# Attend, the o transposes, the feed-forward chunks and ScalarE's copies in another order

**Profiler page.** How to read it: one execution, slowest core, us unless ns; L and a number is a source line. 1 busy time by engine, 2 the same in 40 slices (tenths; PEclk the granted TensorE clock), 3 DMA queues, 4 the chain that set the end, 5 groups by cost and what they waited for, 6 DMA issues and landing times.

```text
span 3523.5 us, 159255 instructions
## 1 busy us (share of the span) xinstructions
PE 3241.9 (92%) x64656; PEld 2539.0 (72%) x64656; DVE 2816.8 (80%) x6588; ACT 2640.4 (75%) x4953; POOL 2878.6 (82%) x2552
## 2 busy tenths in 40 slices
PE   3899999999998999999999999999999999999968
PEld 2677777777777777777777777777777777777735
DVE  7787888878788877888887788888788887887746
ACT  4687777777787778777877778787777777788635
POOL 4998888888888888898888889888888888898600
PEclk9999999999999999999999999999999999999989
DMA  3122322222232222232222222222232222222201
GB/s 88 51 63 67 82 74 60 71 65 63 79 80 52 78 66 63 73 83 58 75 65 64 70 78 70 55 72 63 66 81 75 62 69 64 64 74 63 70 18 39
DMA packets 170000, 235.44 MB, mean 67 GB/s; under 512 B 44486, under 2 KB 65476, under 8 KB 169284
## 3 DMA queue, kind: packets, MB, share of 16 engines
q1 hardware_dynamic: 169284, 225.30, 24.4%
HBM read 21.75 MB, written 2.10 MB: 7 GB/s over the span
## 4 chain that ended last, share of the span: by engine, by line
PE 54%; DVE 19%; issue 14%; ACT 11%; POOL 2%; ACTq 0%; DVEq 0%; DMA 0%; POOLq 0%
PE ps L464 12%; PE ps L471 11%; PE ps L586 8%; PE ps L510 7%; PE ps L549 4%; PE ps L489 4%; PE ps L522 4%; DVE t L923 3%; DVE smax L1108 3%; ACT qk L703 3%; DVE roots L949 2%; DVE dsub L1112 2%; DVE gate L1014 2%; ACT L729 2%; DVE bst L878 1%
## 5 line engine op out<-in xcount | busy, mean ns | idle before, releaser
L1196 POOL TENSOR_TENSOR qk<-qk,rot 128x512 f32<-128x512 f32 x768 | 989.5, 1288 | 135.1 <-DVE t L923 131.5
L1199 POOL TENSOR_TENSOR qk<-qk,t 128x512 f32<-128x512 f32 x768 | 985.6, 1283 | 69.3 <-DVE t L923 9.5
L923 DVE TENSOR_TENSOR t<-ps,rot 128x512 f32<-128x512 f32 x768 | 527.6, 687 | 392.7 <-ACT qk L703 382.3
L1209 POOL TENSOR_TENSOR qk<-qk,roots 128x512 f32<-128x512 f32 x768 | 791.8, 1052 | 6.6 <-DVE roots L995 6.6
L764 ACT ACTIVATE pT<-ps 128x512 f32<-128x512 f32 x384 | 229.9, 599 | 549.6 <-PE ps L471 549.6
L464 PE MATMUL ps<-wqkv_hi,xh 128*128 128x512 f32 x1152 | 567.7, 493 | 59.9 <-ACT qT L738 44.3
L932 DVE TENSOR_REDUCE roots<-sq 128x8 f32<-128x512 f32 x768 | 521.7, 679 | 0.0
L706 ACT ACTIVATE sq<-qk 128x512 f32<-128x512 f32 x768 | 485.1, 632 | 24.4
L703 ACT ACTIVATE qk<-ps 128x512 f32<-128x512 f32 x768 | 456.7, 595 | 61.6 <-PE ps L464 61.5
L471 PE MATMUL ps<-ident,qk 128*128 128x128 f32 x3072 | 462.7, 274 | 14.8 <-POOL qk L1209 11.9
L471 PEld LDWEIGHTS ps<-ident,qk 128*128 128x128 f32 x3072 | 380.1, 141 | 129.6 <-POOL qk L1209 16.6
(11 more groups left out here) (117 smaller groups left out, 6027.5 us busy)
## 6 DMA issues: line engine op xcount, KB each, us to landing
vw<-v_sb SPq DMA_DIRECT2D x1152, 128.0 KB
vw<-v_sb SPq DMA_DIRECT2D x768, 64.0 KB, 2.1
wqkv_raw<-L_ffn_Wqkv SPq DMA_DIRECT2D x36, 256.0 KB, 3.4
qk<-L_attn_X SPq DMA_DIRECT2D x16, 256.0 KB, 2.8
wo_sb<-L_ffn_Wo SPq DMA_DIRECT2D x6, 512.0 KB, 4.2
out<-t SPq DMA_DIRECT2D x8, 256.0 KB, 2.3
w_raw<-L_ffn_W SPq DMA_DIRECT2D x6, 341.0 KB, 3.1
w_sb<-L_ffn_W SPq DMA_DIRECT2D x12, 57.0 KB
```

What stands on the lines that cost most here:

```text
L923: nc.vector.tensor_tensor(t2[:, s, kind, :].rearrange("p (h a d) -> p h a d", a=2, d=DH // 2), x, sin, ALU.mult).then_inc(rotated, 1)
L1196: nc.gpsimd.tensor_tensor(x, x, cos, ALU.mult).then_inc(cos_done, 1)
L1199: nc.gpsimd.tensor_tensor(y, y, t2[:, s, kind, :], ALU.add).then_inc(summed, 1)
L1209: nc.gpsimd.tensor_tensor(x, x, r, ALU.mult).then_inc(normed, 1)
```

**Old kernel.**

- median of 3 runs: 3523.86 us (3520.87 to 3531.17)
- the profiled execution's own time: 3525.28 us
- its span in the profile: 3523.5 us
- TensorE (PE) busy: 3241.9 us, 92%
- GpSimd (POOL) busy: 2878.6 us, 82%
- VectorE (DVE) busy: 2816.8 us, 80%
- ScalarE (ACT) busy: 2640.4 us, 75%
- chain that ended last: PE 54%, DVE 19%, issue 14%, ACT 11%, POOL 2%

**Task.**

```python
# DIM 128, DEPTH 6, HEADS 16, DIM_HEAD 64, WINDOW 32, DIM_INNER 341
def attn_layer(x, Wqkv, qs, ksc, Wo):
    q, k, v = jnp.split(x @ Wqkv, 3, -1)          # to (b, 16, n, 64) each
    q = l2norm(q) * qs
    k = l2norm(k) * ksc
    q = q * cos * scale + rotate_half(q) * sin * scale
    k = k * cos / scale + rotate_half(k) * sin / scale
    out = local_attention(q, k, v)                # each 32 queries see 64 keys, softmax
    return out.transpose(0, 2, 1, 3).reshape(b, n, 1024) @ Wo

def ffn_layer(x, g, bln, W1, b1, W2, b2):
    xn = (x - mu) / jnp.sqrt(var + 1e-05) * g + bln
    a, gate = jnp.split(xn @ W1 + b1, 2, -1)      # 341 columns each
    return a * jax.nn.gelu(gate, approximate=False) @ W2 + b2

for i in range(6):
    x = attn_layer(shift_tokens(x), ...) + x
    x = ffn_layer(shift_tokens(x), ...) + x
```

**Change tried.** On TensorE attend moves from behind the k transposes to behind the output projection or the first feed-forward chunk, and the o transposes move from the end of a unit to the top of the next one (O_LAG 11); o_sb gets two buffers. On VectorE the o_sb product moves behind the second rotary step and its sum of squares. On ScalarE the oT copy moves behind the exponential at the top of the unit; the k half of `square` moves ahead of the gate and pT copies, and within `square` the Square comes first, read from PSUM, and then the copy; Gelu moves from the end of unit 1 to the middle of unit 4; the layer norm copy to xn_hi moves to unit 7. The feed-forward chunks sit in units 1, 1, 3 (gate) and 5, 5, 7 (a), and the down projection at the second place of unit 7. Waits follow these places. The diff leaves out the moved loads of one layer's parameters and, where a block moves, its text at the old place.

```diff
--- before.py
+++ after.py
@@ -50,7 +50,7 @@
 SQRT_MAGIC = float(0x5F3759DF)
 NEWTON = 11
 MASKED = -1e30
-V_LAG, M_LAG, T_LAG, P_LAG, A_LAG, O_LAG, WO_LAG = 2, 6, 7, 9, 10, 10, 12
+V_LAG, M_LAG, T_LAG, P_LAG, A_LAG, O_LAG, WO_LAG = 2, 6, 7, 9, 10, 11, 12
 ROUND, GROUP = 14, 4
 HEADS_W, ROUND_W = 69, 75
@@ -103,7 +103,7 @@
         v_sb = sb("v_sb", [128, 4, 2, 512])
         vw = sb("vw", [128, 2, 4, 512])
-        o_sb = sb("o_sb", [128, 512])
+        o_sb = sb("o_sb", [128, 2, 512])
         oT = sb("oT", [128, 2, 8, 128])
         xt = sb("xt", [128, TILES, 128])
@@ -224,10 +224,10 @@
         T_USES = []
         for n in range(UPB):
-            T_USES += [("q", n), ("k", n)]
+            T_USES += [("o", n), ("q", n), ("k", n)]
             if n == LN_AT:
                 T_USES.append(("ln", n))
-            T_USES += [("p", n), ("v", n), ("o", n)]
+            T_USES += [("p", n), ("v", n)]
             if n == LNB_AT:
                 T_USES.append(("lnb", n))
@@ -253,8 +253,8 @@
             wait(e, T_COPIED[k2], done)
 
-        GATE_AT = {(1, 0): (1, 3), (1, 1): (2, 3), (7, 1): (0, 2)}
-        A_AT = {(3, 0): 0, (3, 1): 1, (5, 0): 2}
+        GATE_AT = {(1, 0): (0, 3), (1, 1): (1, 3), (3, 0): (2, 3)}
+        A_AT = {(5, 0): 0, (5, 1): 1, (7, 0): 2}
 
         def gate_chunk(g, n, place):
@@ -527,7 +527,7 @@
                 if c is not None:
                     if c == 0:
-                        if b == 2 and layer is not None:
+                        if b == 3 and layer is not None:
                             pe.wait_ge(w1_lo_ready, layer + 1)
                         wait(pe, xnl_ready, i + 1)
@@ -540,7 +540,7 @@
                     wait(pe, res1, res1_until(g, n))
                     ffn_chunk(0, W1B, c, FROWS[c])
-                if n == 7 and place == 0 and live(g - 3, BODIES):
+                if n == 7 and place == 1 and live(g - 3, BODIES):
                     if b == 3:
                         pe.wait_ge(ffp_in, (layer + 1) * 64)
@@ -552,6 +552,9 @@
                 for n in range(UPB):
                     now, ffn = live(unit(g, n, 0), NUNITS), live(g - 2, BODIES)
+                    if live(unit(g, n, O_LAG), NUNITS):
+                        wait(pe, o_copied, unit(g, n, O_LAG) + 1)
+                        transposes(g, "o", n, o_sb[:, slot(n, O_LAG, 2), :], to)
                     if now:
                         if n % 2 == 0:
@@ -564,8 +567,6 @@
                         wait(pe, normed, 2 * unit(g, n, T_LAG) + 2)
                         transposes(g, "k", n, qk[:, slot(n, T_LAG, RING), 1, :], tk)
-                    if live(unit(g, n, A_LAG), NUNITS):
-                        attend(g, n)
                     if n == LN_AT and ffn:
 
@@ -575,10 +576,12 @@
                         wait(pe, co, 2 * T + 2)
                         wait(pe, res1, T)
-                        if n in (0, 2):
-                            wait(pe, gate_copied, (g - 3) * NFC + {0: 1, 2: 3}[n])
+                        if n == 0:
+                            wait(pe, res2, g - 3)
+                        elif n == 6:
+                            wait(pe, hid_done, (g - 3) * NFC + 2)
                         else:
-                            wait(pe, hid_done, (g - 3) * NFC + {4: 2, 6: 3}[n])
+                            wait(pe, gate_copied, (g - 3) * NFC + n // 2 + 1)
                         if b == 1 and n == 4 and layer is not None:
                             pe.wait_ge(wo_in, (layer + 1) * 16)
@@ -586,14 +589,13 @@
                         m.then_inc(wo_done, 1)
                     feed_forward(g, b, layer, n, 0)
+                    if live(unit(g, n, A_LAG), NUNITS):
+                        attend(g, n)
                     if live(unit(g, n, P_LAG), NUNITS):
                         wait(pe, expd, unit(g, n, P_LAG) + 1)
                     if live(unit(g, n, V_LAG), NUNITS):
                         project(g, b, layer, n, 2)
-                    if live(unit(g, n, O_LAG), NUNITS):
-                        wait(pe, o_copied, unit(g, n, O_LAG) + 1)
-                        transposes(g, "o", n, o_sb[:, :], to)
                     if n == LNB_AT and ffn:
                         wait(pe, xt_normed, g - 1)
@@ -698,12 +700,11 @@
                 u = unit(g, n, 0)
                 act.wait_ge(projected, 2 * u + kind + 1)
-                y = qk[:, slot(n, 0, RING), kind, :]
+                wait(act, reduced, 2 * u + kind - 1)
+                x = ps[:, P_BANK[kind], :]
+                nc.scalar.activation(sq[:, kind, :], x, ACT.Square).then_inc(squared, 1)
                 wait(act, tk if kind else tq, u - RING + 1)
-                nc.scalar.activation(y, ps[:, P_BANK[kind], :], ACT.Copy).then_inc(qk_copied, 1)
-                act.wait_ge(qk_copied, 2 * u + kind + 1)
-                wait(act, reduced, 2 * u + kind - 1)
-                nc.scalar.activation(sq[:, kind, :], y, ACT.Square).then_inc(squared, 1)
+                nc.scalar.activation(qk[:, slot(n, 0, RING), kind, :], x, ACT.Copy).then_inc(qk_copied, 1)
 
             def gate_copy(g, b, layer, n, place):
@@ -727,6 +728,13 @@
                         act.wait_ge(subbed, u + 1)
                         nc.scalar.activation(dsub[:, s, :], dsub[:, s, :], ACT.Exp, scale=8.0).then_inc(expd, 1)
+                    if live(unit(g, n, O_LAG), NUNITS):
+                        u, h = unit(g, n, O_LAG), half(n, O_LAG)
+                        act.wait_ge(to, u + 1)
+                        if h == 0:
+                            wait(act, wo_done, u // 2 - 1)
+                        nc.scalar.activation(oT[:, u // 2 % 2, 4 * h:4 * h + 4, :].rearrange("p a b -> p (a b)"),
+                                             ps[:, t_bank("o", n), :], ACT.Copy).then_inc(co, 1)
                     if layer is not None and b == 0 and n == 0:
                         high_weights(layer, 1, (0, 1))
@@ -744,6 +752,11 @@
                             nc.scalar.activation(kT[:, h, :, 0:WIN], src[:, :, 128 - WIN:], ACT.Copy)
                         nc.scalar.activation(kT[:, h, :, WIN + t % 2 * 128:WIN + t % 2 * 128 + 128], src, ACT.Copy).then_inc(ck, 1)
+                    if now:
+                        square(g, n, 1)
+                    if n == 4 and live(g - 3, BODIES):
+                        act.wait_ge(gate_copied, (g - 2) * NFC)
+                        nc.scalar.activation(gate[:, :, :].rearrange("p a b -> p (a b)"), gate[:, :, :].rearrange("p a b -> p (a b)"), ACT.Gelu).then_inc(gelu_done, 1)
                     if layer is not None and layer + 1 < DEPTH and b == BATCH - 1 and n == UPB - 1:
                         act.wait_ge(raw_in, layer * 96 + 192)
@@ -762,8 +775,6 @@
                         wait(act, attended, u - 1)
                         nc.scalar.activation(pT[:, s, :, :].rearrange("p a b -> p (a b)"), ps[:, t_bank("p", n), :], ACT.Copy).then_inc(cp, 1)
-                    if now:
-                        square(g, n, 1)
                     if live(unit(g, n, V_LAG), NUNITS):
                         u, par = unit(g, n, V_LAG), half(n, V_LAG)
@@ -783,26 +794,17 @@
                             act.wait_ge(lnp_in, (layer + 1) * 32)
                         act.wait_ge(tlb, g - 1)
+                        nc.scalar.activation(xn, ps[:, t_bank("lnb", n), :], ACT.Identity, bias=lnb_sb[:, 0:1], scale=lng_sb[:, 0:1]).then_inc(clb, 1)
+                    if n == 7 and ffn:
+                        act.wait_ge(clb, g - 1)
                         wait(act, a_done, (g - 2) * NFC)
-                        nc.scalar.activation(xn, ps[:, t_bank("lnb", n), :], ACT.Identity, bias=lnb_sb[:, 0:1], scale=lng_sb[:, 0:1]).then_inc(clb, 1)
-                        act.wait_ge(clb, g - 1)
                         nc.scalar.activation(xn_hi[:, :], xn, ACT.Copy).then_inc(xnh_ready, 1)
-                    if b == 2 and layer is not None and n == 6:
+                    if b == 2 and layer is not None and n == 7:
                         act.wait_ge(w1raw_in, layer * 16 + 16)
                         if layer > 0:
                             act.wait_ge(a_done, layer * (BATCH * NFC))
                         nc.scalar.activation(w1_hi[:, :], w1_raw[:, :], ACT.Copy).then_inc(w1_hi_ready, 1)
-                    if live(unit(g, n, O_LAG), NUNITS):
...
                     gate_copy(g, b, layer, n, 1)
-                    if n == 1 and live(g - 3, BODIES):
-                        act.wait_ge(gate_copied, (g - 2) * NFC)
-                        nc.scalar.activation(gate[:, :, :].rearrange("p a b -> p (a b)"), gate[:, :, :].rearrange("p a b -> p (a b)"), ACT.Gelu).then_inc(gelu_done, 1)
 
             act.wait_ge(raw_in, 96)
@@ -1074,20 +1067,22 @@
                         nc.vector.tensor_tensor(lo, lo, W1B[0:64, 0:128], ALU.add)
                         nc.vector.tensor_tensor(hi, hi, W1B[64:128, 0:128], ALU.add).then_inc(res1, 1)
-                    if n == 7 and live(g - 3, BODIES):
...
                     if now:
```

(27 more changed lines are left out.)

**Effect.** The kernel now needs 5.4% more time.

The changed kernel took 3713.86 us (3711.52 to 3717.54, 4 runs) against 3522.77 us: the ratio is 1.0539, interval 1.0519 to 1.0558. It is slower by 191 us, where 84 us less had been forecast.

A forecast was written before the change was run, and what follows sets the result against it. TensorE was taken to bound the kernel, but not alone. Removed waits of 70 + 17 + 22 = 109 us, less 25 us for jitter, gave net 84 us and 3440 us, range 3380 to 3535.

The forecast's parts named there:

- 84 us less: Whole kernel: net gain forecast, 109 us of removed waits less 25 us given back, for 3440 us.
- TensorE bounds the kernel: Stretch of the 384 units: TensorE busy 3137.9 of 3350 us, idle 212 us; only that idle time can be won.
- Three waits go: TensorE: attend's 70.5 us for the subtraction, o transposes' 17.2 us for o_sb, half of the V projection's 44.3 us for qT.
- the 109 us counted: TensorE: upper sum of the waits taken away, 70 + 17 + 22 us.
- The second copy no longer stands behind pT: ScalarE's second q/k copy: VectorE's 368.6 us of waiting for it shrink; no separate gain is added to the sum.
- the 4.17 us stall behind Gelu: VectorE: one example of stalls expected to shrink with the wait for the second q/k copy.
- a VectorE loop of 7.03 + 0.86 = 7.89 us: VectorE, per unit: busy time plus waiting for scores that follow o_sb, just under TensorE's 8.17 us.
- jitter: VectorE loop against TensorE: because 7.89 us is just under 8.17 us a unit, 25 us of the gain is given back.
- The scores' term: VectorE before the maximum: scores wait for o_sb in the same unit, so VectorE waits 0.86 us for them.
- The other side: Square and oT copy delay the first q copy, scores wait every unit: 9.05 us a unit, 127 us added; slower 0.17.

**Why the prediction was wrong.**

The main cause: the o_sb product, placed on VectorE behind the second rotary step and its sum of squares, ends too late for the scores, which the kernel does not let TensorE start before it. TensorE waited 354.6 us for it in 333 of 384 units. Since TensorE takes its work in order, the next q projection (with its Square and copy on ScalarE) and the output projection came late too, and so did the next rotary steps and the next o_sb on VectorE: a ring, in which each unit starts late because the last one did. With this one instruction moved ahead of the second rotary step, and nothing else, the changed kernel fell from 3713.9 to 3454.2 us; with attend back at its old place too and o_sb behind VectorE's third step, to 3405.6 us.

Point by point:

- *TensorE bounds the kernel, so the change can win only its idle time and lose only by new waits.* Right as an account: TensorE's busy time in the stretch stayed (3137.9 and 3142.6 us), and its idle time rose by 185 of 190 us. Its busy time is not quite a constant, though: it was 3182.7 us in the whole of the kernel with o_sb moved forward, against 3243.4 us in the changed one, for the same matmuls.
- *Three waits go: 70 us (attend for the subtraction), 17 us (o transposes), half of 44 us (V projection for qT).* They went, all 132 us of them, more than the 109 us counted. But the reason given for the first, attend's later place, was not needed: with attend and o_sb back at their old places, and the rest of the change kept, attend waited 4.9 us.
- *The second copy no longer stands behind pT, so VectorE's 368.6 us of waiting for it shrink.* The line was misread: by VectorE's rows in the kernel before, only 140.5 us of it (188 waits) were for the second copy, that of k, and 228.1 us (86 waits) for the first, that of q; the 4.17 us stall behind Gelu was also one for the first. The second copy's wait went as argued, to 13.6 us (51 waits), and so did stalls as long as 4 us. The first copy's rose to 331.1 us (364 waits of some 0.9 us), since the q projection, Square and copy had come to lie inside the ring. Together that is 344.7 us, hardly less.
- *The new order closes a VectorE loop of 7.03 + 0.86 = 7.89 us, just under TensorE's 8.17, and jitter gives back 25 us.* This is the step that failed. The loop was named, but sized as if VectorE had one idle time in it, the 0.86 us for the scores, though it had been idle (3350 - 2699.4) / 384 = 1.69 us a unit before. The scores' term was right: 351.9 us, 0.92 us a unit. The wait for the q/k copies, put at nothing, was 344.7 us, 0.90 us a unit, and smaller waits, most of them for the feed-forward and the output projection, made 0.46 us more. So VectorE was idle (3540 - 2668.1) / 384 = 2.27 us a unit where the sum had added 0.86, and a unit measured 6.95 + 2.27 = 9.22 us, not 7.89 or TensorE's 8.17. The added waits hang on the same late scores, since the q projection and the output projection stand behind them in TensorE's order. The 25 us for jitter stood on no row, and nothing measured answers to it.
- *The other side: Square and the oT copy ahead of the first copy, and scores that wait in every unit, 9.05 us a unit and 3651 us.* This had the right mechanism, a loop that pays the scores and the first copy in every unit, and was given 0.17; it priced the loss at 127 us where 191 was measured. Its terms were not right one by one: with the copy put ahead of Square the changed kernel took 3658.1 us, so the order within square is worth 56 us, 0.15 us a unit, and not 0.58; and the oT copy is mostly hidden, as in 323 of 368 units counted it ended before the q projection that Square waits for. That 3651 us lies near the measured time is in part luck.

Why must the scores wait at all, when they write columns 0 to 255 of the two banks and o_sb reads columns 256 to 511? The kernel guards by bank, and the mask matmul that opens the scores follows the guard closely: in two units read from the trace it starts 0.25 and 0.26 us after o_sb ends. The Trainium skill, "PSUM — Partial Sum Buffer", section "PSUM bank collisions raise a hardware error", states that two engines collide on the same bank and 32-partition quadrant even at disjoint columns, so that the guard must go by bank and quadrant. No run here dropped the guard.

What the rest of the change brings is 3526.9 to 3405.6 us, 3.4%, when attend and o_sb stay where they were: more than the 84 us of the forecast. How it divides between the o transposes, Gelu's place, the second copy and the feed-forward chunks stays open; Square ahead of the copy is not among the gains, since alone in the kernel before it cost 69 us, and undoing it in the kernel with o_sb moved forward gained 12 to 18 us.

**What to carry to other kernels.**

Before a step is moved later on one engine, follow what waits for it through all engines until the path comes back to the step; the time around that ring, waits at every station included, is what a unit costs, and the busy time of any one engine is only a lower bound for it. Where two steps share a PSUM bank, as scores and attend do here, the place of the reader between the two writers decides: moving it from behind the second rotary step to ahead of it was worth 260 us. A long wait that goes away on one line says little until the other lines are summed: 132 us went here, and one line of 355 us came.

**What the runs showed of the hardware.**

Waiting cost TensorE more than the wait. Here are two stretches of the changed kernel, some 2 us apart; behind the busy times stands the granted clock, the share of TensorE's full clock that it was given:

```profile
1436.00:1442.00 6.00, 6.00 (x95) 4.78 (x95) 4.81 (x11) 5.63 (x11) 5.84 (x6) 1.00 0.06 13
1444.00:1448.00 4.00, 3.54 (x73) 2.80 (x74) 2.52 (x7) 0.60 (x1) 3.57 (x4) 0.57 0.69 182
```

Between them TensorE was idle for 2.14 us, waiting for o_sb, and then ran the same matmuls slower:

```profile
1444.46 0.58 PE L483 MATMUL ps<-mask_w,ident_b 128*128 128x256 bf16 x2 [2.14 <-DVE o_sb L1083]
1444.97 1.19 PE L489 MATMUL ps<-kT,qT 64*32 64x64 f32 x64
1446.09 1.11 PE L471 MATMUL ps<-ident,o_sb 128*128 128x128 f32 x4
```

The mask pair took 0.58 us where it took 0.38 after short waits, the scores 1.19 instead of 0.86, the four o transposes 1.11 instead of 0.66. A mean granted clock of 0.57 means that most of that stretch ran at 1.2 GHz and the rest at 2.4. The Trainium skill, "TensorE: Matmul & The Clock Gate", section "What's actually happening", knows the same two levels and calls the lower the idle one; the trace agrees in that the lower level came after idle time, here 2.14 us of it. All of these matmuls lie inside the ring, so such a wait can lengthen its own cause. In the changed kernel the effect is small on the whole: its mean granted clock was 0.97, against 0.98 before. It shows most where the late o_sb was put alone into the kernel before: the mean granted clock fell from 0.98 to 0.86, and TensorE's busy time for the same matmuls rose from 3241.9 to 3784.7 us, 543 of the 1413 us that the kernel became longer.
